# Mixture-of-experts prologue: twelve input slots, routing split in two, one-hot rows last, five weight chunks loaded in it

## What was changed

xbuf gets a third buffer of four slices (twelve load slots for eight), which takes the memory of W3, so that W3 to W5 are now shared with it. `routing` is cut into `choose` (experts, mask, carry) and `place` (weights, ranks, destinations), which stand behind the statistics of odd and even groups; all four `hots` now stand behind the last statistics, and the part of `tables` that needs only the counts becomes `units` and stands ahead of `hots(2)`. GpSimd loads chunks 0 to 2 after 20 slices are normalised (before: 0 to 3 after 24), chunks 3 and 4 after all 32 and ahead of the first gathers, and 5 to 7 behind them. ScalarE prepares the next group's scale after the third slice of a group, not the second. In unit 0 VectorE copies unit 1's turned rows (`x_out`) before its staged weights (`stage_out`), and GpSimd issues the stage gathers for unit 2 at chunks 6 and 7, not 2 and 3.

```diff
--- before.py
+++ after.py
@@ -128,7 +128,7 @@
         at = nc.sbuf_base - 128 * KB
         put = lambda name, cols, dt, kb: nc.alloc_sbuf_tensor_at(name, [128, cols], dt, offset=at + kb * KB)
         W = [put(f"W{c}", 8192, BF16, 16 * c) for c in range(NC8)]
-        xbuf = [put(f"xbuf{i}", 4096, F32, 64 + 16 * i) for i in range(2)]
+        xbuf = [put(f"xbuf{i}", 4096, F32, 48 + 16 * i) for i in range(3)]
         lnst = [put(f"lnst{i}", 4 * D, BF16, 96 + 8 * i) for i in range(4)]
         wqT = put("wqT", KD * D, BF16, 0)
         xt = [put(f"xt{i}", D, F32, 16 + 4 * i) for i in range(NX)]
@@ -226,7 +226,7 @@
         iota_in = sem("iota_in")
         lora_in = sem("lora_in")
         ones_in = sem("ones_in")
-        x_in = [sem(f"x_in{i}") for i in range(8)]
+        x_in = [sem(f"x_in{i}") for i in range(12)]
         ln_out = [sem(f"ln_out{i}") for i in range(4)]
         w0_in = [sem(f"w0_in{c}") for c in range(NC8)]
         w1_in = {c: sem(f"w1_in{c}") for c in range(1, NC8)}
@@ -327,8 +327,12 @@
                                      bass.IndirectOffsetOnAxis(ap=whalf(u, c, half), axis=0),
                                      bounds_check=last_row, oob_is_err=False).then_inc(landed[c], 16)
 
-            g.wait_ge(ln_done, 24)
-            for c in range(4):
+            g.wait_ge(ln_done, 20)
+            for c in range(3):
+                first_weights(c)
+
+            g.wait_ge(ln_done, NSB)
+            for c in range(3, 5):
                 first_weights(c)
             g.wait_ge(idxx_done, 1)
 
@@ -340,9 +344,8 @@
             gather_x(1, 0)
             gather_x(1, 1)
 
-            g.wait_ge(ln_done, NSB)
             g.wait_ge(ptr_done, NSB)
-            for c in range(4, NC8):
+            for c in range(5, NC8):
                 first_weights(c)
             g.wait_ge(idxw_done, 1)
             gather_stage(1, 0)
@@ -361,9 +364,10 @@
                     if c:
                         g.wait_ge(p2_done, 4 * (8 * u + c + 1))
                         gather_w(v, c, 1, w2_in)
-                    if c in (2, 3) and v + 1 < NU:
-                        g.wait_ge(stage_done[c - 2], v)
-                        gather_stage(v + 1, c - 2)
+                    s0 = 2 if u else 6
+                    if c in (s0, s0 + 1) and v + 1 < NU:
+                        g.wait_ge(stage_done[c - s0], v)
+                        gather_stage(v + 1, c - s0)
 
 
                     if c == 1:
@@ -395,23 +399,24 @@
                 y.dma_start(dr3(ln_d[k * 512:(k + 1) * 512, :]), sb3(lnst[k % 4][:, :], 4)).then_inc(ln_out[k % 4], 16)
 
             def x_load(i):
-                y.dma_start(xbuf[i // 4 % 2][:, i % 4 * D:(i % 4 + 1) * D], x_d[i * 128:(i + 1) * 128, :]
-                            ).then_inc(x_in[i % 8], 16)
+                y.dma_start(xbuf[i // 4 % 3][:, i % 4 * D:(i % 4 + 1) * D], x_d[i * 128:(i + 1) * 128, :]
+                            ).then_inc(x_in[i % 12], 16)
 
             y.dma_start(cst[:, :], consts_d).then_inc(cst_in, 16)
             y.dma_start(identb[:, :], identb_d).then_inc(cst_in, 16)
-            for i in range(8):
+            for i in range(12):
                 x_load(i)
             y.dma_start(trib[:, :], trib_d).then_inc(tri_in, 16)
             y.dma_start(oneb[:, :], oneb_d).then_inc(tri_in, 16)
             y.dma_start(iota[:, :], iota_d).then_inc(iota_in, 16)
             for i in range(2):
                 y.dma_start(rT[i][16:17, :], oneb_d[0:1, :]).then_inc(ones_in, 16)
-            for i in range(8, NSB):
-                y.wait_ge(ln_done, i - 7)
+            for i in range(12, NSB):
+                y.wait_ge(ln_done, i - 11)
                 x_load(i)
                 if i % 4 == 3:
-                    ln_store(i // 4 - 2)
+                    ln_store(i // 4 - 3)
+            ln_store(5)
             ln_store(6)
             ln_store(7)
             for u in range(NU):
@@ -584,17 +589,17 @@
                     pe.wait_ge(gate_in, 16)
                 if i:
                     logits(i - 1)
-                if i == 12:
+                if i == 15:
                     pe.wait_ge(tri_in, 32)
-                if i >= 12 and i % 8 == 4:
+                if i >= 15 and i % 8 == 7:
                     ranks(i // 8 - 1)
-                if i >= 19 and i % 8 == 3:
-                    table(i // 8 - 2)
             logits(NSB - 1)
-            table(2)
+            table(0)
             ranks(3)
+            table(1)
             pe.wait_ge(carry_done, 5)
             pe.matmul(PR[0][:, 128:136], oneb[:, :], carry_bf[:, :], start=True, stop=True).then_inc(count_done, 1)
+            table(2)
             table(3)
             pe.wait_ge(sel_done, 1)
             for h in range(2):
@@ -640,10 +645,10 @@
             def stats_of(k):
                 st = stats[:, k % 2 * 48:k % 2 * 48 + 48]
                 for s in range(4):
-                    v.wait_ge(x_in[(4 * k + s) % 8], 16 * (k // 2 + 1))
+                    v.wait_ge(x_in[(4 * k + s) % 12], 16 * ((4 * k + s) // 12 + 1))
                     for h in range(2):
                         own.sig(v.bn_stats(st[:, s * 12 + h * 6:s * 12 + h * 6 + 6],
-                                           xbuf[k % 2][:, s * D + h * 512:s * D + (h + 1) * 512]))
+                                           xbuf[k % 3][:, s * D + h * 512:s * D + (h + 1) * 512]))
                 own.wait()
                 if k >= 2:
                     v.wait_ge(rstd_done, k - 1)
@@ -657,7 +662,8 @@
                 v.scalar_tensor_tensor(nmr[k % 2][:, :], mv[k % 2][:, 0:8:2], -1.0, rstd[k % 2][:, :],
                                        ALU.mult, ALU.mult).then_inc(nmr_done, 1)
 
-            def routing(b):
+            def choose(b):
+
                 lg = g3(LG[b % 2][:, 0:64])
                 sh3, sh23, pk3, rk3 = g3(sh[:, :]), g3(sh2[:, :]), g3(pick[:, :]), cst[:, C_R:C_R + 64]
                 o = [oh[j][:, b * 64:(b + 1) * 64] for j in range(2)]
@@ -701,6 +707,10 @@
                 own.sig(v.tensor_tensor(carry[:, :], carry[:, :], msum[:, :], ALU.add))
                 own.wait()
 
+            def place(b):
+
+                sh3, sh23 = g3(sh[:, :]), g3(sh2[:, :])
+                o = [oh[j][:, b * 64:(b + 1) * 64] for j in range(2)]
                 v.wait_ge(e2_done, b + 1)
                 w0, w1 = wgt[0][:, b * 8:(b + 1) * 8], wgt[1][:, b * 8:(b + 1) * 8]
                 own.sig(v.tensor_scalar(best[:, :], e2[:, :], 1.0, None, ALU.add))
@@ -749,7 +759,7 @@
                                     ALU.is_equal, ALU.mult)
                     v.tensor_scalar(hot[i][:, 256:512], iota[:, :], hi, None, ALU.is_equal).then_inc(hot_done, 1)
 
-            def tables():
+            def units():
 
                 uw = lambda ap: ap.unsqueeze(1).to_broadcast([128, NU, 8])
                 un = lambda ap: ap.unsqueeze(2).to_broadcast([128, NU, 8])
@@ -794,6 +804,9 @@
                     hiU[:, :].rearrange("p (u s) -> p u s", s=2), stU[:, :].unsqueeze(2).to_broadcast([128, NU, 2]),
                     2.0, cst[:, C_S:C_S + 2].unsqueeze(1).to_broadcast([128, NU, 2]), ALU.mult, ALU.add))
                 own.wait()
+
+            def tables():
+
                 v.wait_ge(table_done, 2 * NSB)
                 for h in range(2):
                     own.sig(v.tensor_copy(tabT[h][:, :], TH[h][:, 0:256]))
@@ -934,11 +947,16 @@
                 if k == 3:
                     v.wait_ge(cst_in, 32)
                 if k >= 3 and k % 2 == 1:
-                    routing(k // 2 - 1)
+                    choose(k // 2 - 1)
                 if k >= 4 and k % 2 == 0:
-                    hots(k // 2 - 2)
+                    place(k // 2 - 2)
+            hots(0)
+            place(2)
+            choose(3)
+            hots(1)
+            place(3)
+            units()
             hots(2)
-            routing(3)
             hots(3)
             tables()
             x_out(0, 0)
@@ -946,14 +964,19 @@
             for u in range(NU):
                 if u:
                     y_rows(u - 1)
-                if u + 1 < NU:
+                if u and u + 1 < NU:
                     stage_out(u, 0)
                 if u == 3:
                     way_back()
+                if u and u + 1 < NU:
+                    stage_out(u, 1)
                 if u + 1 < NU:
-                    stage_out(u, 1)
                     x_out(u + 1, 0)
                     x_out(u + 1, 1)
+
+                if u == 0:
+                    stage_out(u, 0)
+                    stage_out(u, 1)
                 quantise(u)
             y_rows(NU - 1)
             for p in range(2):
@@ -1004,13 +1027,13 @@
                 if i >= 16:
                     s.wait_ge(ln_out[k % 4], 16)
                     s.wait_ge(ptr_done, i - 15)
-                s.activation(lnst[k % 4][:, m * D:(m + 1) * D], xbuf[k % 2][:, m * D:(m + 1) * D], AF.Identity,
+                s.activation(lnst[k % 4][:, m * D:(m + 1) * D], xbuf[k % 3][:, m * D:(m + 1) * D], AF.Identity,
```

(4 more changed lines are left out.)

## The computation

```python
# x: (8, 4096, 1024) float32; core c computes x[c]
def moe(h, gate_w, w1, b1, w2, b2):            # E = 8 experts, TOPK = 2, F = 4096
    p = softmax(h @ gate_w, axis=1)
    topk_w, selected = top_k(p, 2)
    topk_w = topk_w / topk_w.sum(axis=-1, keepdims=True)
    combine = (one_hot(selected, 8) * topk_w[..., None]).sum(axis=1)
    y = gelu(einsum('td,edf->tef', h, w1) + b1[None])
    y = einsum('tef,efd->ted', y, w2) + b2[None]
    return einsum('ted,te->td', y, combine)

x = x + moe(layernorm(x), gate_w, w1, b1, w2, b2)
x = x + (layernorm(x) @ int4(kernel) + bias + (layernorm(x) @ a) @ b)
```

## Where the time went without the edit

| | before |
|---|---|
| time, median of 3 runs | 2656.88 us (2652.5 to 2657.18) |
| the profiled execution, its own time | 2653.82 us |
| its span, slowest core (core 1) | 2652.3 us (all cores: 2641.3 to 2652.3 us) |
| TensorE matmul busy | 2449.3 us, 92% |
| TensorE weight load busy | 1633.3 us, 62% |
| VectorE busy | 566.0 us, 21% |
| ScalarE busy | 695.6 us, 26% |
| GpSimd busy | 822.2 us, 31% |
| L517 (`up`) matmuls, x9984 | 1145.4 us |
| L534 (`down`) matmuls, x4992 | 1128.2 us |

### Its profile

The page is one execution under the profiler, slowest core; times in us unless marked ns, Lnnn a source line. Parts: engine busy times, 40 slices in busy tenths (PEclk is TensorE's granted clock), DMA queues, the critical chain, the costliest instruction groups (busy, mean ns, idle before and its releaser), DMA issues.

```text
span 2652.3 us, 44817 instructions; the slowest of 8 cores (2641.3 to 2652.3 us)
## 1 busy us (share of the span) xinstructions
PE 2449.3 (92%) x17369; PEld 1633.3 (62%) x17369; DVE 566.0 (21%) x1079; ACT 695.6 (26%) x1496; POOL 822.2 (31%) x804
## 2 busy tenths in 40 slices
PE   2357999999999999999999999999999999996887
PEld 2334666666666666666666666666666666663333
DVE  4750111111111111111110100111101011103887
ACT  4511222222222222222222222222222222222443
POOL 0012333333333333333333333333333333212331
PEclk9768999999999999999999999999999999998999
DMA  7588149537911693259213941781395111027993
GB/s 228 160 171 159 45 104 181 123 75 139 182 45 53 131 183 78 67 103 212 71 37 69 192 112 46 133 184 40 91 175 108 37 33 53 25 90 235 309 319 136
DMA packets 147025, 327.24 MB, mean 123 GB/s; under 512 B 82035, under 2 KB 82419, under 8 KB 130052
## 3 DMA queue, kind: packets, MB, share of 16 engines
q0 software_dynamic: 112928, 211.79, 40.6%
q1 hardware_dynamic: 33892, 112.59, 12.1%
HBM read 1428.30 MB, written 68.16 MB: 564 GB/s over the span
## 4 chain that ended last, share of the span: by engine, by line
PE 86%; DVE 3%; DMA 3%; another core or an unknown queue 2%; issue 2%; ACT 2%; DVEq 0%; SPq 0%; ACTq 0%; POOL 0%; POOLq 0%
PE P L517 40%; PE Y L534 40%; PE Y L566 3%; DMA ln<-lnst 1%; DMA xbuf<-x 1%; PE T L498 1%; DVE stats L645 1%; PE Y L570 1%; DVE stats L910 1%; DVE xt L906 1%; DVE xt L902 0%; ACT tln L1056 0%; PE Y L488 0%; ACT hT L991 0%
## 5 line engine op out<-in xcount | busy, mean ns | idle before, releaser
L517 PE MATMUL P<-xT,W 128*128 128x256 bf16 x9984 | 1145.4, 273 | 0.9 <-DVE xT L843 0.9
L534 PE MATMUL Y<-W,hT 128*128 128x512 bf16 x4992 | 1128.2, 379 | 0.0
L517 PEld LDWEIGHTS P<-xT,W 128*128 128x128 bf16 x9984 | 975.9, 98 | 164.8 <-issue 1.2
L326 POOL DMA_INDIRECT W<-wcat,idx_w x532 | 552.8, 1039 | 1347.1 <-PE Y L534 720.3
L1028 ACT ACTIVATE hT<-P,b 128x256 bf16<-128x256 f32 x1248 | 523.9, 471 | 1690.9 <-PE P L517 1678.3
L534 PEld LDWEIGHTS Y<-W,hT 128*128 128x128 bf16 x4992 | 488.4, 98 | 522.6
L843 DVE COPY xT<-T 128x1024 bf16<-128x1024 bf16 x78 | 53.9, 691 | 1258.7 <-PE T L498 1257.5
L852 DVE TENSOR_TENSOR ysb<-Y,b 128x512 f32<-128x512 f32 x156 | 100.6, 687 | 460.1 <-PE Y L534 460.1
L862 DVE COPY W<-stage 128x4096 bf16<-128x4096 bf16 x76 | 92.9, 1223 | 236.6 <-PE Y L534 172.6
L566 PE MATMUL Y<-wqT,tlT 128*128 128x512 bf16 x512 | 124.4, 387 | 0.0
L309 POOL DMA_INDIRECT xg<-ln,idx_x x78 | 75.2, 964 | 87.2 <-DMA ln<-lnst 66.4
(11 more groups left out here) (145 smaller groups left out, 659.2 us busy)
## 6 DMA issues: line engine op xcount, KB each, us to landing
ys<-ysb SPq DMA_DIRECT2D x78, 512.0 KB
xbuf<-x SPq DMA_DIRECT2D x32, 512.0 KB, 7.3
W<-wcat POOLq DMA_DIRECT2D x8, 2048.0 KB, 39.2
xt<-x SPq DMA_DIRECT2D x32, 512.0 KB, 9.9
W<-wcat,idx_w POOLq DMA_INDIRECT x532
ln<-lnst SPq DMA_DIRECT2D x8, 1024.0 KB, 9.3
kst<-fk SPq DMA_DIRECT2D x16, 512.0 KB
y<-ysb SPq DMA_DIRECT2D x16, 512.0 KB
```

The source lines that it names most:

```text
L326: g.indirect_dma_start(W[c][:, half * 4096:(half + 1) * 4096], None, wcat_d, bass.IndirectOffsetOnAxis(ap=whalf(u, c, half), axis=0), boun ...
L517: ins = pe.matmul(P[q % 3][:, fl % 2 * BT:(fl % 2 + 1) * BT], W[c][:, k * CF + fl * 128:k * CF + (fl + 1) * 128], xT[u % 2][:, k * BT:(k + ...
L534: ins = pe.matmul(Y[2 * s + m][:, :], hT[n % 3][:, fj * BT + s * 128:fj * BT + (s + 1) * 128], W[c][:, 4096 + fj * D + m * 512:4096 + fj * ...
```

## Timing with the edit

Run time went down by 1.2%.

| | before | after |
|---|---|---|
| time, median of 5 executions each | 2656.88 us (2652.5 to 2901.69) | 2630.83 us (2613.98 to 2731.36) |
| ratio of the undisturbed executions | | 0.988, 95% interval 0.9837 to 0.9922 |
| profiled execution, its own time | 2653.82 us | 2630.83 us |
| spans of its eight cores | 2641.3 to 2652.3 us | seven from 2603.5 to 2616.7 us, core 6 2629.3 us |
| mean span of the eight cores | 2645.3 us | 2612.8 us |

The account below looks back on a forecast made before the run. Behind about 260 us TensorE was taken as the bound, untouched by the change; about 21 us from idle time and reduced clock in unit 0 plus 12 us from its earlier start made 33 us: 2624 us, range 2608 to 2642.

Parts of the forecast that it names:

- The hole in unit 0: TensorE's 19.12 us idle before unit 1's second turn, and the reduced clock behind it, both go: together about 21 us.
- The start of the units: Unit 0's start, at 190.43 us before, was to come near 178 us, a gain of 12 us.
- the last normalised slice: End of normalising x in the prologue, put at about 116 us instead of 141.
- Which resource sets the start: Before unit 0, VectorE's indices were to come at some 168 us and the DMA engines be free at about as much.
- price of 13 us a chunk: Weight loading ahead of the units: 63 us for five chunks, about 13 each; two more chunks ahead of the first gather.
- The way to the other side: Early chunks starve x loads and ln stores; unit 0 starts over 20 us later, about 2662 us; unlikely, slower 0.03.
- The sum: The gains in unit 0 and at its start together: 33 us, giving 2624 us.

## Afterwards

### Why the prediction was right in size, and which parts of it were not

The forecast was 2624 us (2608 to 2642), faster, from 21 us in unit 0 and 12 us at its start. The kernel went from 2656.88 to 2630.83 us, ratio 0.988 (0.9837 to 0.9922). **Main cause:** VectorE no longer holds back unit 1's turned rows until staged weights have landed (an idle stretch of TensorE of 16.3 to 19.5 us by core, gone), and the units start 17.9 us earlier on seven of eight cores (mean 169.0 us for 186.9), since VectorE waits less for ScalarE's second weight on its way to the first indices (3.8 us in all for 17.3). The metric sees less than this, because it is the slowest core, and the early weight chunks made one core late in the profiled execution (in the other one of 2631 us only the spans are known, 2618.3 to 2629.6 us on four of its cores).

1. **The hole in unit 0: right, 21 us foretold, 20.1 measured.** From the first up matmul to the end of the last down matmul the mean went from 2223.9 to 2203.8 us. The forecast gave all of it to the order of the copies. With that order as the only change the kernel took 2638.94 and 2641.14 us; the stretch up to the last down matmul fell to 2208.7 us, by 15.2 of the 20.1, and a wait of up to 5.0 us for the last weight chunk showed in the hole's place, with a reduced clock behind it (6.53 us for 32 up matmuls, 3.66 after the change). After the whole change, with one chunk more issued ahead of the units, there is no such wait; no run adds that chunk alone. The hole hid a second, shorter wait.
2. **The tail gives back 2 us.** From the last down matmul to the end the mean rose from 235.1 to 237.2 us, which is why the two ends of the units' stretch and of the kernel differ (20.1 and 18.0 us). The cores before range over 232.9 to 237.4 us there. With the order of the copies as the only change it was 237.4 us, and in four other kernels with that order 235.8 to 239.6 us on the mean and 231.1 to 245.4 by core, so 2 us is within what this stretch varies by; a cause is not shown.
3. **The start of the units: too cautious on the ordinary cores.** Foretold 178 us, measured 164.5 to 173.2, mean 169.0. I had put the last normalised slice at 116 us; it was normalised at 98 to 105 us. The step that failed is that I counted only VectorE's work that was moved, two blocks of one-hot rows of 9.7 us each, and not its waits. On the mean of the seven cores VectorE was busy for 110.2 us up to the first indices before and for 110.1 after; what changed is what it waited for. Its waits for ScalarE's second weight fell from 17.3 to 3.8 us and those for x from 23.1 to 14.3 us (6.3 of these 8.8 us ahead of 45 us), those for ScalarE's scale rose from 10.4 to 14.2 us and the rest, short gaps, by 2.6 us, so that the indices came 16.0 us earlier, at 158.3 us for 174.3. The other 1.9 of the 17.9 us lie behind the indices, above all because the first gather no longer waits for the store of ln. The moved blocks are in fact paid back later: on core 1 the last statistics came 36.0 us earlier (90.74 for 126.69 us), and the 54.1 us from there to the first gather became 67.5.
4. **Two parts of the prologue carry this about equally.** With routing in one piece again the units start at 176.2 us on the mean, and with two blocks of one-hot rows back in the loop at 176.3 us; either costs 7 us of the 17.9. Both parts of the change put other work between VectorE's request to ScalarE and its use of the answer: the waits for the second weight, 3.8 us after the change, were 10.2 us in the first of these two kernels (with 3.8 us more for the scale, whose preparation was put back too) and 12.7 in the second. That the one-hot rows stand last has nothing to do here with the store of ln, for which no first gather waited in that run either.
5. **Which resource sets the start: half right.** The forecast had VectorE's indices and the free DMA engines at about the same time, 168 us. On the seven cores the DMA engines ran out of work between 149 and 156 us and the first gather was issued at 156 to 163 us, as soon as the indices were there; no gather waited for a store. So the indices alone decided. The forecast had the engines free 12 us or more too late, although its price of 13 us a chunk was on the low side: it divided 63 us by five, where the rows show four chunks and half a stage, so 14 each.
6. **The way to the other side was real, on one core.** I had named it, early chunks that starve the loads of x, as unlikely and as a matter of all cores. In the profiled execution core 6 waited 20.2 us for x, one load took 38.40 us to land, and the core started its units at 191.32 us, 9.4 us later than before, and ended at 2629.3 us where the others ended at 2616.7 or less. On another chip, with the first three chunks issued four slices earlier, every core waited 23.6 to 25.9 us for x, started at 190.8 to 194.5 us, and the kernel took 2637.45 to 2642.5 us. With them four slices later than in the change, on that chip too, no core waited for x behind 45 us, and an undisturbed execution took 2612.63 us. While both queues had work the DMA engines served them one packet for one (557 of the weights and 554 of x and ln on core 6 from 80 to 111 us), at 0.79 us of an engine for a packet of the weights. So the chunks are the cause, and the threshold of 20 slices lies at its edge: two other kernels with that threshold (routing in one piece, two blocks of one-hot rows in the loop) had no late core in their profiled executions. Why the edge caught core 6 and not core 0 is not settled: its x and ln traffic from 20 to 73 us ran at 289 GB/s and that of core 0 from 20 to 71 us at 310, so that it came to the edge with more still to land; what slowed it before, no run here tells.
7. **The sum came out near partly by luck.** The mean span of the eight cores fell by 32.5 us (2645.3 to 2612.8), against 33 foretold: 14.5 us at the start, 20.1 in the units, less 2.1 in the tail. But the 14.5 are 17.9 us gained on seven cores, where I had 12, and 9.4 lost on one, where I had nothing. The time of the slowest core fell by 26. No execution lay near 2624 us: two took 2613.98 and 2617.1 us and two 2630.83 and 2631.14 us, and the forecast falls between the pairs.

With eight slots for x and all else as in the change the kernel took 2644.92 to 2654.97 us, ratio 0.9983: every core waited 32 to 36 us for x. The third buffer is thus what lets the last load be issued together with the chunks (half a microsecond ahead of them on core 6) and not 11 us behind them (85.58 us for 74.51 on one core with eight slots), and without it the early chunks take back nearly all that the rest gives.

### To carry to other kernels

Before a large load is started early "because the DMA engines are free", find the last small load that the critical engine still needs and issue it first, with some microseconds between them; half a microsecond was not enough on one core in eight. Here starting the large loads 11 us later cost the other cores nothing (the units started at 168.3 us on the mean for 169.0), and no slow core was seen in what could be read of six executions on another chip. On a program of several cores read the start of a stage on each core, not on the slowest alone, since the time is that of the one core on which a race between two transfers goes wrong. And an engine that asks another for a small result should have its next independent work placed between the request and the use; work moved only to be "out of the way" is worth as much as the wait that it then covers.

### What the runs showed of the hardware

A load of 512 KB of x landed after a median of 10.9 us on core 0 in the company of other loads and stores of its own queue (20 to 71 us). Beside three weight chunks that are converted from float32 to bfloat16 on the way, the slowest took 38.40 us after the change, 44.8 us with eight slots and 49.2 us with the chunks four slices earlier.

On core 6, from 80 to 111 us, the weight queue had 557 packets in 88.3% of the engines' time and the queue of x and ln 554 in 12.8% (the shares add up to slightly over 1): worked out, 0.79 us of an engine for a packet of the weights (0.883 x 16 x 31 / 557) and 0.11 us for one of x or ln (0.128 x 16 x 31 / 554). The count is as even elsewhere: 381 beside 382 on core 1 from 78 to 100 us, and 544 beside 546 on core 4 from 70 to 100 us with the chunks four slices earlier.

The Trainium skill, page "DMA: Bandwidth & Descriptors", section "Queues, rings and completion order", says that each DMA engine takes turns between the queues that have work for it, a packet at a time. The trace agrees: 557 packets beside 554. So each queue got as many packets through as the other, whatever they cost, and the one with the heavy packets gets most of the time. For the queue of x and ln this meant 18 packets a microsecond on core 6, for 104 from 20 to 73 us when it was all but alone (5515 packets in 53 us).

The rate told of it too: with weight chunks under way the engines moved 179 GB/s on core 6 with all 16 of them busy (80 to 111 us), and 289 GB/s without them (20 to 73 us). A busy share near 1 is thus not one rate, and the bytes that a stage needs have to be divided by the rate of the kind of transfer that runs in it.
